# Expert layers: expert 0's second layer ahead of the biases, four PSUM banks for the first layer, and the end of the block tile by tile

## What was changed

TensorE's order becomes first(0), first(1), the gate sums, second(0), the biases, and then first(n+1) and second(n) in turn. From expert 2 on the first layer uses four banks. Expert 0's tiles start `facc`, and the biases are added to it. Splits of the weights move to other places, h16 has two buffers for three. At the end the sums of rows are taken in four parts between the last second layer's matmuls, VectorE mixes tile by tile, and ScalarE normalises the first batch's four row tiles in two passes each, with stores that wait for it alone.

```diff
-H_BANKS = (3, 5)
+H_BANKS = (3, 5, 0, 4)
...
+    def h_bank(n, k):
+        return bank[:, H_BANKS[(n * HK + k) % (4 if n > 1 else 2)]]
...
-                    pe.wait_ge(h_evac, n * HK + k - 1)
+                    pe.wait_ge(h_evac, q - (3 if q >= 2 * HK + 4 else 1))
...
-                if k >= 2:
-                    pe.wait_ge(o_evac, k - 1)
+                pe.wait_ge(o_evac, OK + k - 1)
...
         first(1)
-        first(2, between={4: gate_sums, 8: turn_gates})
+        gate_sums()
+        second(0, between={(2, 0, IT - 1): turn_gates})
         biases()
-        for n in range(E - 3):
+        for n in range(1, E - 1):
+            first(n + 1)
             second(n)
-            first(n + 3)
-        second(E - 3)
-        second(E - 2)
-        def first_batch():
-            pool_rows(0)
-        second(E - 1, between={OK - 1: first_batch})
-        pool_hidden(0)
-        pool_rows(1)
-        pool_phi(0)
+        second(E - 1, between={(1, 0, 3): lambda: pool_rows(0), (2, 0, 3): lambda: pool_rows(1), (2, 1, 2): lambda: pool_hidden(0),
+                               (3, 0, 0): lambda: pool_phi(0), (3, 0, 3): lambda: pool_rows(2)})
+        pool_rows(3)
...
+            if g == 2:
+                act.wait_ge(par_in, 128)
+                do(b2_16[:, 0], b2[:], ACT.Copy, scale=SCALE).then_inc(b2_parts, 1)
+                split2_high(act, 0)
...
         first(0, between={IT: chances})
-        split2_high(act, 0)
+        first(1, between={IT - 1: chosen})
         split1_high(act, 2)
-        first(1, between={IT - 1: chosen})
         split2_high(act, 1)
-        split1_high(act, 3)
-        first(2, between={8: gate_rows})
-        for n in range(E - 3):
-            if n + 4 < E:
-                split1_high(act, n + 4)
-            first(n + 3)
-            split2_high(act, n + 2)
-        split2_high(act, E - 1)
+        gate_rows()
+        first(2)
+        for n in range(2, E):
+            if n + 1 < E:
+                split1_high(act, n + 1)
+            split2_high(act, n)
+            if n + 1 < E:
+                first(n + 1)
...
+        act.wait_ge(means_made, 1)
+        for m in range(CH):
+            do(y[:, m], y[:, m], ACT.Identity, bias=means[:, m:m + 1]).then_inc(centred, 1)
+        act.wait_ge(rstd_ready, 6)
+        for m in range(CH):
+            act.wait_ge(centred, m + 1)
+            do(y[:, m], y[:, m], ACT.Copy, scale=rstd[:, m:m + 1]).then_inc(first_mixed, 1)
...
+        gate_column(0)
+        first_tile(0)
         ts(gate16[:, 0], gates, SCALE, None, ALU.mult).then_inc(gate_parts, 1)
...
+        first_tile(1)
+        split1_low(dve, 2)
+        first_tile(2)
         dve.wait_ge(gT_full, 1)
         nc.vector.tensor_copy(gT16[:, 1], bank[0:E, TURN_BANKS[1]].bitcast(F16)).then_inc(gT_evac, 1)
+        first_tile(3)
+        split2_low(dve, 1)
+        for k in range(OK):
+            bias_tile(k)
+        for n in range(1, E - 1):
             gate_column(n)
             for k in range(OK):
+                if k == 0 and n + 2 < E:
+                    split1_low(dve, n + 2)
+                if k == OK - 1:
+                    split2_low(dve, n + 1)
                 second_tile(n, k)
...
+        second_tile(E - 1, 0)
+        second_tile(E - 1, 1)
+        pool_mean(0)
+        second_tile(E - 1, 2)
         early_exit(0)
         mix(range(0, 2))
+        second_tile(E - 1, 3)
+        mix(range(2, 3))
         pool_mean(1)
-        mix(range(2, 4))
+        mix(range(3, 4))
...
-        norm_apply(dve, 4, rows_of(0), mixed)
-        norm_apply(dve, 5, rows_of(1), mixed)
```

More of the change, by code:

```diff
@@ L1090 @@
 TURN_BANKS = (0, 1)
+POOL_BANKS = ((SUM_BANK, LOGIT_BANK), H_BANKS[0:2])
 @dataclass
@@ L1128, in feed_forward @@
     power = sb("power", [P, M])
+    means = sb("means", [P, CH])
     wp2w = sb("wp2w", [P, P])
@@ L1141, in feed_forward @@
     phi = sb("phi", [P, B])
-    h16 = sb("h16", [P, 3, 2, IT, B * S], F16)
+    h16 = sb("h16", [P, 2, 2, IT, B * S], F16)
     h32 = sb("h32", [P, H32, S])
@@ L1158, in feed_forward @@
     gate_parts, gT_full, gT_evac, b2_parts = map(sem, ("gate_parts", "gT_full", "gT_evac", "b2_parts"))
-    summed, mixed, power_made = sem("summed"), sem("mixed"), sem("power_made")
+    summed, mixed, first_mixed, power_made = map(sem, ("summed", "mixed", "first_mixed", "power_made"))
+    means_made, centred = sem("means_made"), sem("centred")
     pool_full, pool_made, hidden_full, hidden_made, phi_full, phi_exp, phi_step, phi_made = map(sem, (
@@ L1164, in feed_forward, with o_tile @@
     HK, OK = len(FFN_H), len(FFN_O)
-    def h_bank(k):
-        return bank[:, H_BANKS[k % 2]]
+    def h_bank(n, k):
+        return bank[:, H_BANKS[(n * HK + k) % (4 if n > 1 else 2)]]
     def o_bank(k):
         return bank[:, O_BANKS[k % 2]]
+    def o_tile(n, k):
+        return n * OK + k + (OK if n else 0)
     def norm_rows(dve, i, ms):
@@ L1276, in sync @@
         for m in range(M):
-            sp.wait_ge(mixed, m + 1)
+            if m < CH:
+                sp.wait_ge(first_mixed, m + 1)
+            else:
+                sp.wait_ge(mixed, m - CH + 1)
             sp.dma_start(out_dram.rearrange("b (m p) h -> (b m) p h", p=P)[m], y[:, m]).then_inc(stored, 16)
@@ L1306, in first @@
                     pe.wait_ge(y16_low, 2 * h + 2)
+                q = n * HK + k
                 if n or k >= 2:
-                    pe.wait_ge(h_evac, n * HK + k - 1)
+                    pe.wait_ge(h_evac, q - (3 if q >= 2 * HK + 4 else 1))
                 for a in range(HT):
                     for i, (w, x) in enumerate(PARTS):
-                        last = mm(h_bank(k), w1_16[:, n % 2, w, a, t * P:(t + 1) * P],
+                        last = mm(h_bank(n, k), w1_16[:, n % 2, w, a, t * P:(t + 1) * P],
                                   y16[:, x, a, h * S:(h + 1) * S], start=(a == i == 0),
@@ L1321, in second @@
             for k in range(OK):
-                pe.wait_ge(o_evac, n * OK + 4 + k - 1)
+                if n or k >= 2:
+                    pe.wait_ge(o_evac, o_tile(n, k) - 1)
                 for j in range(2):
@@ L1326, in second @@
                         for i, (h, w) in enumerate(PARTS):
-                            last = mm(o_bank(k)[:, j * H:(j + 1) * H], h16[:, n % 3, h, t, m * P:(m + 1) * P],
+                            last = mm(o_bank(k)[:, j * H:(j + 1) * H], h16[:, n % 2, h, t, m * P:(m + 1) * P],
                                       w2_16[:, n % 2, w, t, :], start=(t == i == 0),
                                       stop=(t == IT - 1 and i == len(PARTS) - 1))
-                    if j == 0 and k in between:
-                        between[k]()
+                        if (k, j, t) in between:
+                            between[k, j, t]()
                 last.then_inc(o_full, 1)
@@ L1361, in biases, with pool_rows @@
                 last.then_inc(o_full, 1)
-        def pool_rows(b):
-            pe.wait_ge(o_evac, E * OK + 2 * b + 2)
+        def pool_rows(k):
+            b, half = divmod(k, 2)
+            pe.wait_ge(o_evac, E * OK + k + 1)
             for a in range(HT):
-                for c in range(CH):
-                    last = mm(bank[:, SUM_BANK, a * B + b:a * B + b + 1], facc[:, b * CH + c, a * P:(a + 1) * P],
+                for c in range(2 * half, 2 * half + 2):
+                    last = mm(bank[:, POOL_BANKS[b][a], 0:1], facc[:, b * CH + c, a * P:(a + 1) * P],
                               ones[:, 0:1], start=(c == 0), stop=(c == CH - 1))
-            last.then_inc(pool_full, 1)
+            if half:
+                last.then_inc(pool_full, 1)
         def pool_hidden(b):
@@ L1418, in first @@
                 act.wait_ge(h_full, n * HK + k + 1)
-                if k == 0 and n > 2:
-                    act.wait_ge(o_full, (n - 2) * OK + 4)
+                if k == 0 and n > 1:
+                    act.wait_ge(o_full, (n - 1) * OK + 4)
                 if k == 0:
@@ L1425, in first @@
                 bias = b1[:, n % 2, t:t + 1]
-                do(h32[:, k % H32], h_bank(k), ACT.Relu, bias=bias, scale=1.0 / SCALE)
-                do(h16[:, n % 3, 0, t, h * S:(h + 1) * S], h_bank(k), ACT.Relu, bias=bias, scale=1.0 / SCALE)\
+                do(h32[:, k % H32], h_bank(n, k), ACT.Relu, bias=bias, scale=1.0 / SCALE)
+                do(h16[:, n % 2, 0, t, h * S:(h + 1) * S], h_bank(n, k), ACT.Relu, bias=bias, scale=1.0 / SCALE)\
                     .then_inc(h_evac, 1)
@@ L1442, in gate_rows @@
             do(gT16[:, 0], bank[0:E, TURN_BANKS[0]].bitcast(F16), ACT.Copy).then_inc(gT_evac, 1)
-        do(b2_16[:, 0], b2[:], ACT.Copy, scale=SCALE).then_inc(b2_parts, 1)
         first(0, between={IT: chances})
-        split2_high(act, 0)
+        first(1, between={IT - 1: chosen})
         split1_high(act, 2)
-        first(1, between={IT - 1: chosen})
         split2_high(act, 1)
-        split1_high(act, 3)
-        first(2, between={8: gate_rows})
-        for n in range(E - 3):
-            if n + 4 < E:
```

(63 more changed lines are left out.)

## The program it belongs to

```python
logits = einsum('bsh,he->bse', x, Wr) + br
top_vals, top_idx = top_k(softmax(logits), 3)
ew = softmax(top_vals)
for e in range(12):
    sel = top_idx == e
    w_e = sum(where(sel, ew, 0)) / maximum(sel.sum(), 1)
    h = relu(x @ w1[e] + b1[e])
    out += sel.any(-1)[..., None] * (w_e * (h @ w2[e] + b2[e]))
phi = sigmoid(relu(out.mean(axis=1) @ Wp1 + bp1) @ Wp2 + bp2)
out = out * (1.0 - (phi > 0.7)[:, :, None] * 0.8)
x = layernorm(x + out)
```

## Where the time went without the edit

| what | value |
|---|---|
| median of 3 runs | 1513.2 us (1511.14 to 1515.55) |
| profiled execution | 1513.14 us, span 1511.4 us, granted clock 0.976 |
| PE busy | 1422.6 us (94%) |
| DVE, ACT, POOL busy | 1129.0, 1060.1, 704.5 us |
| chain that ended last | PE 70%, DVE 9%, issue 7%, POOL 5%, ACT 5%, DMA 4% |
| first layers, L1311 PE | 720 matmuls, 170.2 us, mean 387 ns |
| second layers, L1327 PE | 1440 matmuls, 162.9 us, mean 276 ns |

### Profiler output for the unedited kernel

One profiled execution on the slowest core, in us unless ns is written; L12 is line 12 of the kernel. 1 busy time (PEld: TensorE's weight loads), 2 busy tenths in 40 slices (PEclk: granted clock), 3 DMA queues, 4 the chain that ended last, 5 costly groups with the idle time before them and its releaser, 6 DMA issues.

```text
span 1511.4 us, 38181 instructions
## 1 busy us (share of the span) xinstructions
PE 1422.6 (94%) x15004; PEld 1133.0 (75%) x15004; DVE 1129.0 (75%) x1992; ACT 1060.1 (70%) x2136; POOL 704.5 (47%) x619
## 2 busy tenths in 40 slices
PE   5679999999999999999999999999877999999995
PEld 3459888897888889888888888888853465665675
DVE  5579999999999999999999999998765421221224
ACT  6467887878788887878888787887646646546430
POOL 0535545455554544555545455544327534435330
PEclk9799999999999999999999999999999899999997
DMA  3000203112020211202021120302330211111100
GB/s 115 1 1 23 57 2 58 23 37 36 23 58 2 58 23 37 36 23 58 9 51 31 29 37 22 57 13 33 69 77 31 70 36 36 59 47 36 36 1 29
DMA packets 101000, 55.92 MB, mean 37 GB/s; under 512 B 74572, under 2 KB 93016, under 8 KB 100824
## 3 DMA queue, kind: packets, MB, share of 16 engines
q1 hardware_dynamic: 100824, 53.47, 14.8%
HBM read 35.62 MB, written 1.05 MB: 24 GB/s over the span
## 4 chain that ended last, share of the span: by engine, by line
PE 70%; DVE 9%; issue 7%; POOL 5%; ACT 5%; DMA 4%; DVEq 0%; SPq 0%; POOLq 0%; ACTq 0%
PE bank L387 8%; PE bank L1327 8%; PE bank L1311 7%; PE bank L542 5%; PE bank L588 4%; PE bank L559 4%; PE bank L529 3%; PE bank L577 3%; PE bank L568 3%; DVE con L878 3%; DMA sqo<-oo 3%; PE bank L469 2%; ACT h L1427 2%; PE bank L477 2%; PE bank L485 2%
## 5 line engine op out<-in xcount | busy, mean ns | idle before, releaser
L878 DVE SCALAR_TENSOR_TENSOR con<-bank,taps,con 128x1022 f32<-128x1022 f32 (+2 forms) x192 | 245.4, 1278 | 13.0 <-ACT con L657 8.4
L1633 POOL TENSOR_TENSOR h<-h 128x512 f16<-128x512 f32 x120 | 147.4, 1231 | 162.6 <-ACT h L1427 155.5
L1034 POOL TENSOR_TENSOR gl<-const_sb,gc 128x512 f16<-128x512 f32 x128 | 129.6, 1039 | 144.2 <-DVE gc L888 84.3
L387 PE MATMUL bank<-x,qkv 128*128 128x512 f16 x768 | 184.5, 392 | 10.8 <-DVE con L878 10.8
L1311 PE MATMUL bank<-y,w 128*128 128x512 f16 x720 | 170.2, 387 | 10.8 <-ACT h L1427 8.1
L1426 ACT ACTIVATE h<-bank,b 128x512 f32<-128x512 f32 x120 | 82.4, 687 | 122.0 <-PE bank L1311 120.2
L1327 PE MATMUL bank<-w,h 128*128 128x256 f16 x1440 | 162.9, 276 | 1.7 <-DVE facc L1542 1.2
L1327 PEld LDWEIGHTS bank<-w,h 128*128 128x128 f16 x1440 | 141.6, 99 | 23.5 <-DVE facc L1542 3.6
L1311 PEld LDWEIGHTS bank<-y,w 128*128 128x128 f16 x720 | 64.1, 99 | 112.1 <-ACT h L1427 47.7
L387 PEld LDWEIGHTS bank<-x,qkv 128*128 128x128 f16 x768 | 73.2, 100 | 93.3 <-issue 12.3
L936 DVE TENSOR_TENSOR X<-X,bank 128x512 f16<-128x512 f16 x192 | 129.6, 682 | 15.2 <-PE bank L477 13.4
(11 more groups left out here) (217 smaller groups left out, 3924.3 us busy)
## 6 DMA issues: line engine op xcount, KB each, us to landing
w<-in_w SPq DMA_DIRECT2D x24, 640.0 KB, 4.5
w_qkv<-in_W_qkvz SPq DMA_DIRECT2D x16, 512.0 KB, 3.9
w_z<-in_W_qkvz SPq DMA_DIRECT2D x16, 256.0 KB, 2.8
w_out<-in_W_out SPq DMA_DIRECT2D x16, 256.0 KB, 3.0
Z<-in_xT SPq DMA_DIRECT2D x2, 512.0 KB, 5.7
y<-in_x SPq DMA_DIRECT2D x1, 1024.0 KB, 8.1
sqo<-oo SPq DMA_TRANSPOSE x64, 3.1
out_dram<-y SPq DMA_DIRECT2D x8, 128.0 KB, 1.8
```

The costliest lines, as they stand in the source:

```text
L387: last = mm(bank[:, b], qkv16[:, w, a, t * P:(t + 1) * P], x16[:, x, a, b * S:(b + 1) * S], start=(a == k == 0), stop=(a == HT - 1 and k = ...
L878: stt(out=out, in0=bank[:, 0:B, 0:S - k], scalar=taps[:, par, t, TAPS - 1 - k:TAPS - k], in1=out, op0=ALU.mult, op1=ALU.add).then_inc(tap_ ...
L1034: last = tt(gl[:, g % 2, k].rearrange("p (m r) d -> p m r d", m=2), upper.unsqueeze(1).unsqueeze(1).broadcast_to([P, 2, R, P]), gc[:, par, ...
L1633: tt(h16[:, n % 3, 1, t, at], h32[:, k % H32], h16[:, n % 3, 0, t, at], ALU.subtract).then_inc(h_low, 1)
```

## Measured

Change in run time: -1.7%.

The new kernel takes 1486.23 us (median of 4 runs, 1482.38 to 1487.57) against 1512.17 us for the kernel before in the same set (4 runs, 1510.22 to 1515.55): the ratio is 0.9828, 95% interval 0.9802 to 0.9853, so 25.9 us less. The profiled spans are 1511.4 and 1485.6 us.

The account below looks back on a forecast made before the run. TensorE was taken to bound the experts, held up in the steady part only by first-layer read-out and weight splits. Terms 10 + 12 + 5 - 2 = 25 us less, put at 1489 us, range 1482 to 1498.

Parts of the forecast that it names:

- steady part: Experts, 1217.88 to 1450.65 us: four banks and earlier weight splits remove 10.1 us of TensorE stalls; saved about 10 us.
- The start: First layers 0 to 2, biases, expert 0's second layer: new order ends them near 1206, not 1217.88 us; saved 12 us.
- the end: Last tile's add to span end: row sums in parts, ScalarE's share, earlier stores cut 19.7 to about 14.5; saved 5 us.
- the small matmuls: Inside the last second layer: more small matmuls stand there, costing about 2 us.
- The step that failed: In the start: expert 1 ends near 1173 us, biases stall 2 us, and the same work ends near 1206 us.
- The strongest way to slower: Late gates stall second(0), costing 12 us and 6 more; ScalarE holds first layers, taking 10: about 1516 us; slower 0.02.

## Review

### Why the prediction came close, and which terms of its sum were off

The forecast was 25 us less, put at 1489 us; measured were 25.9 us less, 1486.23 us. The main cause of the gain is that in the experts' steady part TensorE no longer waits: nine first and nine second layers went from 245.9 to 234.5 us, 11.4 of the 25.8 us between the two profiled spans. The start gives 9.2 us and the end 5.6, less 1.2 for the small matmuls.

That the sum came so close is in part luck. The start was forecast 2.8 us too large; the steady part and the end were forecast 1.4 and 0.6 us too small, the small matmuls cost 0.8 less than forecast, and 0.8 us came from code that the change doesn't touch. When the new kernel was run again beside the kernel before, the gain was 21.2 us (1487.66 against 1508.86 us).

**Steady part, forecast 10 us less, measured 11.4.** The forecast said that the first layers stall because with two PSUM banks a unit's matmuls wait for ScalarE to read out the unit before last, and the second layers because the next expert's weight split comes late. Both were shown. The new kernel with two banks in place of four needed 243.0 us for the same 18 blocks, and the kernel before with four banks 237.5 us: the banks are worth 8.4 to 8.6 us, the earlier splits, with the order that allows them, 2.9 to 3.0 us. In the latter kernel a second layer's third tile still waited behind the load of a bias row and two splits, 3.0 us in all. ScalarE is not made faster by the banks; in the new kernel it starts a unit every 1.30 us as before (1222.28, 1223.58, 1224.87 us), but two banks make TensorE and ScalarE take turns, and with four both run. The term was too small because it took 1.31 us for six matmuls, a unit that includes its start, for a first layer of 13.1 us; unhindered it takes 12.95 us.

The 12.95 us are 215.8 ns for each of 60 matmuls of 512 columns, and 13.10 us for 120 matmuls of 256 columns is 109.2 ns each. The Trainium skill, "TensorE: Matmul & The Clock Gate", section "Back-to-back issue gap", gives N / 2.4 + 2.5 ns as the gap of a single matmul of N columns at the upper clock, 215.8 and 109.2 ns. By that, the trace agrees. The same section states about 131 ns a matmul of 512 columns for a sustained stream with weight loads; this stream, with a weight load for each matmul, does not show that, and the measurement decides.

**Start, forecast 12 us less, measured 9.2 in the first trace: this is the term that was mis-sized.** The stretch runs from expert 0's first matmul until the first layers of experts 0 to 2, the biases and expert 0's second layer are all done: 77.3 us before, 68.1 us after. The order came as forecast: expert 1's first layer ends at 1172.3 us, the gates stand at 1175.6 us, and the second layer of expert 0 never waits for them. TensorE's waits for ScalarE in the first layers went from 8.1 to 1.4 us: the two waits behind weight splits, of 4.1 and 2.6 us, are gone, and the 1.4 us that stay were there before. With one split put back ahead of expert 1's read-outs, 2.5 us of waiting and 2.4 us of time came back. What the forecast did not name is that the clock had also fallen behind those two waits, to 0.51 from 1167 to 1170 us and 0.66 from 1185 to 1188 us in the kernel before. The mean granted clock of the stretch went from 0.90 to 0.93; 0.10 of 77.3 us and 0.07 of 68.1 us are 7.7 and 4.8 us, an estimate of what the lower level cost. So some 6.7 us of the gain are waits and some 3 us clock, less 0.8 us of longer waits in the biases (0.6 us before, 1.4 after). No run moved expert 0's second layer alone, so what its place by itself is worth is not shown.

The step that failed is the one that gave expert 2's first layer its unhindered time behind the biases. It took 15.7 us instead of the 13.1 that were counted, which is nearly all of the 2.8 us that are missing, as this table of windows of the new kernel shows (width, busy time of PE, PEld, DVE, ACT, POOL, then granted clock, DMA share, GB/s):

```profile
1172.00:1187.00 15.00, 15.00 (x143) 13.03 (x142) 8.23 (x17) 4.84 (x6) 3.18 (x3) 1.00 0.29 89
1187.00:1190.00 3.00, 1.61 (x15) 0.92 (x13) 3.00 (x5) 0.00 (x0) 0.00 (x0) 1.00 0.00 0
1190.00:1193.00 3.00, 3.00 (x15) 1.52 (x13) 1.76 (x4) 0.00 (x0) 0.00 (x0) 0.52 0.00 0
1193.00:1197.00 4.00, 4.00 (x11) 1.42 (x10) 0.00 (x0) 1.26 (x2) 0.76 (x1) 0.51 0.00 0
1197.00:1208.00 11.00, 10.94 (x52) 4.91 (x51) 0.00 (x0) 10.23 (x17) 8.55 (x9) 1.00 0.01 2
```

TensorE is half idle while the biases run, and then is granted the lower level, 1.2 GHz (clock 0.5), till about 1197 us. The kernel before paid the same behind its biases, with a second layer of 15.9 us, which this window of it lies in:

```profile
1203.00:1206.00 3.00, 3.00 (x16) 2.13 (x15) 1.49 (x1) 0.10 (x1) 0.00 (x0) 0.50 0.63 239
```

The forecast counted that second layer's lowered clock as a cost of the old order that would go, and it moved to another layer. Taking VectorE's split out of the biases removed TensorE's wait of 1.2 us and won 1.4 us of the stretch, but the clock fell all the same, so the fall doesn't need that wait. That the sparse work of the biases is the cause was not shown by itself.

The size of this term also varies by itself. The kernel before with four banks from expert 3 on, which has the old start unchanged, took 74.0 us for the stretch that took 77.3 us in the kernel before; the new kernel run again took 66.6 instead of 68.1 us. So the start's gain lies between 5.9 and 10.7 us by these four traces, and the difference goes with the clock: its mean over the stretch is 0.90 in the kernel before and 0.95 in the one with four banks, 0.93 and 0.95 in the two traces of the new kernel.

**End, forecast 5 us less and 2 us more, measured 5.6 less and 1.2 more.** From the last tile's add to the end of the span it is 14.1 us; the forecast was about 14.5. With VectorE normalising the first batch again it was 16.0 us, so 1.9 us are ScalarE's share with the earlier stores, and the remaining 3.7 us are left for the sums of rows in parts and the mixing tile by tile, together; no run separated these two. The small matmuls inside the last second layer cost 1.2 us, less than forecast.

**The strongest way to slower** had the gates hold the second layer and ScalarE hold the first layers despite four banks, for 1516 us. Neither happened: the gates stood at 1175.6 us, before the first tile's read-out needed them at 1176.0, and with four banks nothing but TensorE stands in the chain of the steady part.

The remaining 0.8 us of the difference between the two traces arose ahead of the experts, in code that the change doesn't touch.

### What to carry to other kernels

When two engines take turns on two banks, compare each one's own pace before blaming the slower: here both needed about 1.3 us a unit, and two more banks won 0.95 us of every 13.9 us without making either faster. A split that the next stage needs is worth moving a stage earlier; here that won 3 us and added up with the banks. A matmul stage that follows sparse TensorE work should be priced with the clock that the trace shows there: here the lower clock behind the biases went from a second layer to a first layer when the order changed.

### What the runs showed of the hardware that was not expected

A short idle time of TensorE is followed by a lower clock in one execution and not in another. The old start has one such idle time behind a weight split, in the kernel before and in the kernel before with four banks from expert 3 on, whose instructions are the same up to there. The first of each pair of windows holds it:

```profile
1182.00:1185.00 3.00, 1.04 (x3) 0.43 (x4) 0.00 (x0) 3.00 (x5) 1.01 (x1) 0.77 0.98 354
1185.00:1188.00 3.00, 3.00 (x10) 1.03 (x8) 0.00 (x0) 1.32 (x3) 1.29 (x2) 0.66 0.18 70
```

```profile
1178.00:1181.00 3.00, 0.44 (x3) 0.11 (x2) 0.00 (x0) 2.69 (x4) 0.19 (x1) 1.00 0.85 264
1181.00:1184.00 3.00, 2.94 (x14) 1.19 (x13) 0.00 (x0) 2.56 (x5) 2.49 (x3) 1.00 0.44 173
```

The idle time is 2.57 us in the first and 2.56 us in the second. In the first the clock falls (0.77, then 0.66), in the second it stays at 1.00. Behind the longer wait that comes ahead of it, 4.14 us in the first and 3.98 us in the second, the clock fell in both, to 0.51 and 0.50 over 3 us. A difference of one or two us between two kernels with such gaps should not be read from one trace of each. The Trainium skill, "TensorE: Matmul & The Clock Gate", section "What's actually happening", states that the clock has two levels and that the point at which it changes varies; the traces agree, with 0.50 and 1.00 as the levels seen over whole windows.
